# Weights of eight experts loaded during the attention, and whole-array products without a reader at both ends of it

**Profile.** One profiled execution on the slowest core, in us unless ns is written; L12 is line 12 of the kernel. 1 busy time (PEld: TensorE's weight loads), 2 busy tenths in 40 slices (PEclk: granted clock), 3 DMA queues, 4 the chain that ended last, 5 costly groups with the idle time before them and its releaser, 6 DMA issues. The chain is left out here.

```text
span 890.2 us, 16189 instructions
## 1 busy us (share of the span) xinstructions
PE 676.0 (76%) x4569; PEld 464.2 (52%) x4569; DVE 535.4 (60%) x1350; ACT 411.8 (46%) x795; POOL 347.5 (39%) x433
## 2 busy tenths in 40 slices
PE   1699999991355365999999999603958799689997
PEld 0232333330233234888888888502536578467775
DVE  4468887876784111566666666347994377763443
ACT  2589999851443232444444544302225454352222
POOL 4556563556777400456555555611220222010000
PEclk9999999855598677999999999856557999889999
DMA  5233333534878733454554554098640000000001
GB/s 190 65 96 96 125 108 119 186 119 137 240 220 250 222 94 88 128 159 141 157 157 147 152 153 129 1 336 256 242 177 1 0 1 0 0 1 24 14 9 47
DMA packets 98796, 106.69 MB, mean 120 GB/s; under 512 B 33717, under 2 KB 87050, under 8 KB 98080
## 3 DMA queue, kind: packets, MB, share of 16 engines
q1 hardware_dynamic: 85376, 77.82, 29.4%
q0 software_dynamic: 10752, 25.84, 7.9%
q10 hardware_dynamic: 2592, 2.10, 0.7%
HBM read 67.17 MB, written 47.13 MB: 128 GB/s over the span
## 5 line engine op out<-in xcount | busy, mean ns | idle before, releaser
L1190 POOL DMA_INDIRECT yt_dram<-XS,target x128 | 126.0, 984 | 148.5 <-ACT XS L1275 87.3
L444 ACT ACTIVATE probs<-ps 128x1024 f32<-128x1024 f32 x128 | 122.7, 1033 | 10.3 <-PE ps L387 10.2
L754 POOL DMA_INDIRECT xs_dram<-XS,slots x96 | 97.8, 1018 | 44.6 <-issue 28.0
L402 PE MATMUL ps<-probs,vals 128*32 128x256 f32 x1024 | 89.6, 426 | 1.9 <-DVE part L510 1.9
L651 PE MATMUL ps<-big,xh 128*128 x256 | 77.3, 302 | 6.8 <-issue 6.8
L652 PE MATMUL ps<-big,xh 128*128 x256 | 72.9, 285 | 0.0
L653 PE MATMUL ps<-big,xl 128*128 x256 | 71.1, 278 | 0.0
L1049 PE MATMUL ps<-shared_w,xt 128*128 128x384 f32 x64 | 33.1, 652 | 44.9 <-ACT xt L1083 44.9
L1284 DVE TENSOR_TENSOR xl<-ps,xh 128x512 fp32r<-128x512 f32 x64 | 44.2, 691 | 26.2 <-ACT xh L1254 24.0
L387 PE MATMUL ps<-q,k 32*128 32x256 f16 x512 | 53.5, 292 | 5.9 <-ACT probs L444 5.0
L651 PEld LDWEIGHTS ps<-big,xh 128*128 128x128 f32 x256 | 49.8, 195 | 14.8 <-issue 14.6
(11 more groups left out here) (273 smaller groups left out, 1781.1 us busy)
## 6 DMA issues: line engine op xcount, KB each, us to landing
XS<-xs_dram SPq DMA_DIRECT2D x128, 134.5 KB
parts_in<-yt_dram SPq DMA_DIRECT2D x16, 768.0 KB, 5.6
xs_dram<-xs_dram SPq DMA_DIRECT2D x32, 134.5 KB
split_dram<-split SPq DMA_DIRECT2D x16, 256.0 KB, 2.4
k<-split_dram SPq DMA_DIRECT2D x64, 64.0 KB, 2.3
q<-split_dram SPq DMA_DIRECT2D x64, 64.0 KB, 2.2
raw<-L_ffn_wg SPq DMA_DIRECT2D x32, 96.0 KB
raw<-L_ffn_wu SPq DMA_DIRECT2D x32, 96.0 KB
```

What stands on the lines that cost most here:

```text
L402: mm = nc.tensor.matmul(mix(r)[32 * j:32 * j + 32, mine // 2, :], vals[:, r4, k, mine, j, :], probs[:, w - k + j // 2, j % 2, k, :], start ...
L444: nc.scalar.activation(probs[:, w, :, :, :], scores(w % 2), ACT.Exp, scale=ALPHA).then_inc(exped, 1)
L754: nc.gpsimd.indirect_dma_start(out=c.xs_dram, out_offset=bass.IndirectOffsetOnAxis(ap=slots[:, t, j:j + 1], axis=0), in_=c.XS[:, t, :], in ...
L1190: nc.gpsimd.indirect_dma_start(out=c.yt_dram, out_offset=bass.IndirectOffsetOnAxis(ap=target[:, s // 2 % META, s % 2 * 2 + n:s % 2 * 2 + n ...
```

**Old kernel.**

- time, median of 3 runs: 890.32 us (887.89 to 892.06)
- profiled execution: its own time, and its span: 892.16 us, 890.2 us
- TensorE, matmul / weight load busy: 676.0 / 464.2 us
- VectorE, ScalarE, GpSimd busy: 535.4, 411.8, 347.5 us
- mean granted TensorE clock: 0.865
- moved by DMA: 106.69 MB, mean 120 GB/s

**Reference program.**

```python
def _L0_xattn_ref(q, k, v):
    ...
    qk = ALPHA * jnp.einsum('bhdq,bhdk->bhqk', qn, kn)
    sm = jax.nn.softmax(qk, axis=-1)
    out = jnp.einsum('bhqk,bhdk->bhdq', sm, vh)

def _L0_ffn_ref(hidden_states, gate_w, wg, wu, wd, sg, su, sd):
    ...
    scores = jax.nn.sigmoid(x @ gate_w)
    topk_w, topk_i = jax.lax.top_k(scores, TOP_K)
    ...
    g = jnp.einsum('td,edf->tef', x, wg)
    u = jnp.einsum('td,edf->tef', x, wu)
    act = jax.nn.silu(g) * u
    routed = jnp.einsum('tef,efd,te->td', act, wd, combine)
    ...
    shared = jax.nn.silu(hidden_states @ sg) * (hidden_states @ su) @ sd
    return routed + shared

x = x + jnp.tanh(g_xattn[0]) * _L0_xattn_ref(_layernorm(x, axis=-1), ctx_2048, ctx_2048)
x = x + jnp.tanh(g_ffn[0]) * _L0_ffn_ref(_layernorm(x, axis=-1), ...)
```

**Modification.** Experts 0 to 7 are loaded into a buffer of their own, one in each of the attention's steps 7 to 14, at the end of SyncE's work of the step, and rounded from there after the attention. The ring of three buffers serves experts 8 to 31: two are loaded at once, the third (expert 10) when expert 7 has been rounded. Room for the buffer comes from placing two small arrays inside `tmp`. TensorE gets products whose results nobody reads, over all 128 rows and columns: 8 of 128 columns in each of steps 3 and 4, and 4 of 256 columns in each of steps 16 to 20, behind unit 4 of 8. The hunks that pass the new buffer and its semaphore along are left out.

```diff
@@ -21,6 +21,7 @@
 EXPERTS, F_EXP, TOP, F_SH = 32, 96, 6, 192
 GROUP, TILES = 4, 3
 GF = GROUP * F_EXP
+EARLY = 8
 HID, QBLOCK, RANK = 1024, 64, 16
 
 
...
@@ -125,11 +126,11 @@
         made = sem("made")
         PART = 4
         loaded = [sem(f"loaded{n}") for n in range(NT // PART)]
-        bn = sb("bn", [P, NT, 6])
+        bn = scratch[:, 0, 0:6 * NT].rearrange("p (t n) -> p t n", t=NT)
         bn_ready, stats_ready, log_ready, vals_set = sem("bn_ready"), sem("stats_ready"), sem("first_log_ready"), sem("vals_set")
         gates_in = sem("gates_in")
         summed = sem("summed")
-        g_in = sb("g_in", [P, 4])
+        g_in = scratch[:, 1, 0:4]
         block = ctx.enter_context(nc.Block())
 
         @block.sync
...
@@ -227,6 +228,7 @@
         LATE = 3
         SLOTS = 4
         floored_ready = ctx_of_route.enter_context(nc.semaphore("floored_ready"))
+        early_in, early_clear = (ctx_of_route.enter_context(nc.semaphore(n)) for n in ("early_in", "early_clear"))
         route = route_parts(nc, ctx_of_route, c, i, floored_ready)
         x_ready = route.x_ready
         c.CT = sb("CT", [P, NT, KT, P])
...
@@ -246,6 +248,7 @@
         tmp = sb("tmp", [P, 3, D])
         part = sb("part", [P, 2, 2, D])
         mine_rows = sb("mine_rows", [P, 2])
+        early_raw = sb("early_raw", [P, EARLY, SLICE])
         c.X = sb("X", [P, NT, D])
         context_in = [sem("context_in0"), sem("context_in1")]
         xn_ready, square_ready, sums_ready = sem("xn_ready"), sem("square_ready"), sem("sums_ready")
...
@@ -317,7 +320,8 @@
                 sp.dma_start(x_dram[t], c.X[:, t, :]).then_inc(spilled, 16)
 
             route.prepare_sync(sp)
-            staggered(flat([(1, load_heads), (0, store), (AHEAD + 3, spill)]))
+            staggered(flat([(1, load_heads), (0, store), (AHEAD + 3, spill)])
+                      + [(AHEAD + 2, EARLY, lambda e: load_expert(sp, i, e, early_raw[:, e, :], early_in))])
             sp.wait_ge(spilled, 16 * (NT + 5))
 
         @block.gpsimd
...
@@ -348,6 +352,9 @@
                 last.then_inc(vals_ready, 16)
 
             staggered(flat([(2, high), (0, squares), (3, fill)]), 0, 7)
+            pool.wait_ge(vals_ready, 16 * 4)
+            nc.gpsimd.memset(early_raw[96:P, :, KT * 2 * F_EXP:], 0.0).then_inc(early_clear, 1)
+            pool.wait_ge(early_clear, 1)
             route.prepare_gpsimd(pool)
             staggered(flat([(3, fill)]) + [(AHEAD + 2, SUMMED, lambda t: add_parts(nc.gpsimd, pool, t))]
                       + flat([(2, high), (0, squares)]) + route.gpsimd(pool), 7, STEPS)
...
@@ -405,6 +412,17 @@
                     mm.then_inc(weighed, 1)
                 return of_tile
 
+            def keep_busy(t):
+                ch = (NT + t - 12) // 2
+                pe.wait_ge(route.s.exp_ready, ch + 1)
+                for n in range(2):
+                    for a in range(2):
+                        nc.tensor.matmul(c.ps[:, 7, 0:D], c.ones8[:, :], square[:, n, a, :], start=True, stop=True)
+
+            def keep_busy_early(t):
+                for n in range(8):
+                    nc.tensor.matmul(mix(0)[:, 0, 0:P], c.ones8[:, :], c.ones16[:, :], start=True, stop=True)
+
             scores_of_route, ranks_of_route, turns_of_route = route.tensor(pe)
             stages = []
             for w in range(UNITS):
...
@@ -412,9 +430,9 @@
                 if w == 1:
                     stages += scores_of_route
                 if w == 4:
-                    stages += ranks_of_route
+                    stages += ranks_of_route + [(NT, AHEAD, keep_busy)]
                 if w == 5:
-                    stages += flat([(0, sum_heads), (0, turn_context)]) + turns_of_route
+                    stages += [(AHEAD - 2, 2, keep_busy_early)] + flat([(0, sum_heads), (0, turn_context)]) + turns_of_route
             staggered(stages, 0, STEPS)
 
         @block.scalar
...
@@ -984,6 +1002,7 @@
         xt = route.xt
         silu = route.wide[:, EXPERTS * NT:].rearrange("p (r f) -> p r f", r=2)
         gated = silu
+        raw_of = lambda e: early_raw[:, e, :] if e < EARLY else raw[:, (e - EARLY + 1) % RAW, :]
         raw_in, clear, sw_in, padded = [sem(f"raw_in{n}") for n in range(RAW)], sem("clear"), sem("sw_in"), sem("padded")
         w_high, w_low = sem("w_high"), sem("w_low")
         y_stored = [sem("y_stored0"), sem("y_stored1")]
...
@@ -1004,10 +1023,10 @@
         def _(sp):
             sp.wait_ge(clear, 1)
             rows = []
-            for e in range(EXPERTS):
-                if e >= RAW:
-                    sp.wait_ge(w_low, e - RAW + 1)
-                load_expert(sp, i, e, raw[:, e % RAW, :], raw_in[e % RAW])
+            for e in range(EARLY, EXPERTS):
+                if e - EARLY >= RAW - 1:
+                    sp.wait_ge(w_low, max(EARLY, e - RAW + 1))
+                load_expert(sp, i, e, raw_of(e), raw_in[e % RAW])
                 if e >= EXPERTS - 8:
                     if e == EXPERTS - 8:
                         route.pad_sync_wait(sp)
...
@@ -1015,7 +1034,7 @@
                     rows[:] = values(nc, mybir.EngineType.SP, c.padding[0:1, first:first + 4], EXPERTS * REGION - P)
                     for row in rows:
                         sp.dma_start(c.xs_dram[bass.ds(row, P), :], c.xs_dram[EXPERTS * REGION:, :]).then_inc(padded, 16)
-                if e == 1:
+                if e == EARLY + 1:
                     for k in range(KT):
                         part = slice(P * k, P * (k + 1))
                         sp.dma_start(sw[:, k, 0:F_SH], i["L0_ffn_sg"][part, :]).then_inc(sw_in, 16)
...
@@ -1073,8 +1092,11 @@
         @block.scalar
         def _(act):
             def high(e):
-                act.wait_ge(raw_in[e % RAW], 48 * (e // RAW + 1))
-                nc.scalar.copy(W[:, e, 0:SLICE], raw[:, e % RAW, :]).then_inc(w_high, 1)
+                if e < EARLY:
+                    act.wait_ge(early_in, 48 * EARLY)
+                else:
+                    act.wait_ge(raw_in[e % RAW], 48 * ((e - EARLY) // RAW + 1))
+                nc.scalar.copy(W[:, e, 0:SLICE], raw_of(e)).then_inc(w_high, 1)
 
             def keep_x(t):
                 act.wait_ge(turned, t + 1)
...
@@ -1118,7 +1140,7 @@
         def _(dve):
             def low(e):
                 dve.wait_ge(w_high, e + 1)
-                nc.vector.tensor_tensor(W[:, e, SLICE:], raw[:, e % RAW, :], W[:, e, 0:SLICE].bitcast(F32),
+                nc.vector.tensor_tensor(W[:, e, SLICE:], raw_of(e), W[:, e, 0:SLICE].bitcast(F32),
                                         ALU.subtract).then_inc(w_low, 1)
 
             def multiply(t):
```

More of the change, by code:

```diff
@@ L117, in cleared_scope, with load_and_constants @@
     return sb, sem
-def load_and_constants(nc, c, i, ctx_in, context_in, vals):
+def load_and_constants(nc, c, i, ctx_in, context_in, vals, scratch):
     with ExitStack() as ctx:
@@ L282, in head_rows @@
             return slice(32 * head_of(w, j), 32 * head_of(w, j) + 32)
-        load_and_constants(nc, c, i, ctx_in, context_in, vals)
+        load_and_constants(nc, c, i, ctx_in, context_in, vals, tmp)
         def add_parts(with_engine, eng, t):
@@ L518, in _ @@
             staggered(flat([(AHEAD + 2, finish), (1, floor), (0, norm), (3, low), (2, scale)]) + first + second, 0, STEPS)
-        return route, STEPS
+        return route, STEPS, (early_raw, early_in)
 def norm_parts(nc, ctx, c, name, banks, start=0, keep=None, added=None):
@@ L968, in route_parts, with finish_dispatch @@
     return r
-def finish_dispatch(nc, c, i, route, begin):
+def finish_dispatch(nc, c, i, route, begin, early_raw, early_in):
     with ExitStack() as ctx:
@@ L1949, in flamingo @@
             c.position = early.enter_context(nc.sbuf_tensor("position", [P, P], F32))
-            route, begin = head_attention(nc, c, i, early, dram("split_dram", (NT, P, 4, D), F16), c.x_dram, c.ct_dram,
+            route, begin, early_experts = head_attention(nc, c, i, early, dram("split_dram", (NT, P, 4, D), F16), c.x_dram, c.ct_dram,
                                           c.xs_dram[EXPERTS * REGION:, :])
@@ L1953, in flamingo @@
             c.W = c.big[:, :].rearrange("p (e n) -> p e n", e=EXPERTS)
-            finish_dispatch(nc, c, i, route, begin)
+            finish_dispatch(nc, c, i, route, begin, *early_experts)
             expert_tiles(nc, c)
```

**Outcome.** Change in run time: -1.1%.

The changed kernel takes 881.65 us (median of 4 runs, 880.09 to 882.43) beside 891.07 us for the kernel before (median of 4, 887.89 to 892.06): ratio 0.9889, 95% interval 0.9851 to 0.9928. The profiled execution's span is 878.4 us, where it was 890.2 us. All ratios here are of fast runs alone, which leaves out three slower ones: 904.95 and 908.26 us of the kernel before, and 909.85 us of the kernel with products of 32 x 32.

The account below looks back on a forecast made before the run. TensorE and ScalarE, nearly tied, bound the attention (clock 0.50 in its last two steps); afterwards ScalarE's rounding waits for weight transfers. 890.3 - 3.5 (products) - 6 (early loads), about 880.5 us, range 872 to 887.

Parts of the forecast that it names:

- the time would fall to about 880.5 us: Whole kernel: 890.3 - 3.5 - 6, about 880.5 us; chance 0.80 of faster by over 0.5%, 0.14 within 0.5%, 0.06 slower.
- eight experts without a transfer behind the barrier bring 6 us, with VectorE as the next limit: After the attention: the first eight experts' part loses ScalarE's waits but keeps VectorE; 22 us become about 16, 6 us gained.
- the loads cost about nothing during the attention: During the attention: the early loads find DMA engines a third busy and cost about nothing.
- the whole-array products give back 8.5 us in the two slow steps and cost 5 us, net 3.5 us gained: Attention's last five steps: products show 1 us each, 5 us lost; holding the clock returns 8.5 us; net 3 to 4 gained.
- TensorE was not idle when the clock fell: Attention's last two steps, clock 0.50: TensorE was running mostly 32-row and 32-column products, its whole-array ones ended some steps before.
- an earlier end of the attention reaches the end of the kernel: From attention to kernel end: the sum took the products' 3.5 us off the kernel's time in full.
- the products in the third and fourth steps fall at a clock that is already full, and bring nothing: Steps 3 and 4: the products fall into idle time at an already full clock; effect nothing.
- the products need the whole array to act: Attention's last steps: the clock fell under mostly 32-row and 32-column products; added whole-array products, if they hold it, return 8.5 us.

**Why the prediction came out, and where it did not hold.**

The main cause: the early loads alone are the whole gain, as far as the runs can tell. With them and without any product the kernel took 880.78 us, ratio 0.9919 (0.9894 to 0.9944) to the kernel before; with the products and without the loads it took 890.81 us, ratio 1.0007 (0.9977 to 1.0036); with both 881.65 us.

The stage between the barrier behind the attention and the last output of the shared expert shows it in eight executions, in us (the experts count from 0; the load of expert 10 is the first that has to wait for the early eight):

| | barrier | barrier to load of expert 10 | barrier to last output | last output |
|---|---|---|---|---|
| before | 212.5 | 25.8 | 131.1 | 343.6 |
| before, second profile | 205.6 | 26.1 | 137.6 | 343.1 |
| products only | 208.2 | 25.3 | 135.5 | 343.7 |
| both (the change) | 207.0 | 19.0 | 124.5 | 331.5 |
| loads only | 205.6 | 19.2 | 126.6 | 332.2 |
| loads, products on 32 x 32 | 207.5 | 19.2 | 127.1 | 334.6 |
| loads only, 2.4 MB copied in 3 copies | 207.0 | 19.0 | 129.0 | 336.0 |
| both, 2.4 MB copied in 24 copies | 208.8 | 22.5 | 129.3 | 338.1 |

- **That the time would fall to about 880.5 us:** it is 881.65 us, but that it came so near is luck: two terms missed in opposite directions. The products, put at 3.5 us gained, brought nothing (ratio 1.0007); the loads, put at 6 us, brought 7.2 us by their ratio and 9.7 us by the medians. (The terms as written, 890.3 - 3.5 - 6, make 880.8 us and not 880.5.)
- **That eight experts without a transfer behind the barrier bring 6 us, with VectorE as the next limit:** the mechanism was right, the size rather too small. The load of expert 10, which VectorE's remainder of expert 7 releases, starts 19.0 to 19.2 us behind the barrier and not 25.3 to 26.1 us, some 6.6 us earlier. VectorE is busy for 9.56 of 10 us there, as forecast. The forecast counted 22 us that become 16, up to ScalarE's eighth rounding; up to this load both are 3 to 4 us longer, as it is VectorE that frees the buffer. The 15.76 us of ScalarE's idle time that it named were not to be won: only 4.0 of them lay behind the barrier. From the barrier to the last output the mean of the three rows without early loads is 134.7 us and of the three with them and without copies 126.1 us, 8.6 us less; the last outputs themselves differ by 10.7 us in the mean. In the time, the medians differ by 9.7 us (890.48 and 880.78 us), while the ratio of the loads alone stands for 7.2 us (5.0 to 9.4). Whether more than the 6.6 us was won, and by what, is open. One candidate is the 2.4 MB less in the queue, which the forecast took to cost nothing but the wait: put back in three large copies, they held the rounding of expert 10 back by some 3 us in the trace, but the time (883.83 us, ratio 0.9895) does not show a loss clear of the noise.
- **That the loads cost about nothing during the attention:** this held. With the loads alone they were issued from 87 to 153 us, and the steps kept their pace: five steps took 46.33 us there (from the routing score at 105.49 us on) and 46.30 us in the kernel before (from 106.45 us on).
- **That the whole-array products give back 8.5 us in the two slow steps and cost 5 us, net 3.5 us gained:** this step failed. The cost in the steps was right: with the clock at 1.00 the five steps took 49.6 us with them and 44.4 us without, 5.2 us. At the barrier it was 1.4 us (207.0 beside 205.6 us), as VectorE was the last engine at work in both, without a gap in its last 28 us. The gain was read from one execution as a property of the kernel. The same kernel, profiled again, kept 1.00 through these steps and took 9.34 and 8.48 us for them; with the early loads and no product it was the same. A fourth execution without products (loads and three large copies) lost it only in the last step, 12.3 us long. The five steps took 53.2, 44.4, 44.4 and 48.2 us in the four executions without the 20 products, mean 47.6 us, and 49.4 to 49.6 us in the four with them: on average of these few the products cost 2 us of the steps instead of bringing 3.5; the barriers came at 207.7 us in the mean without them and 207.9 us with them.
- **That TensorE was not idle when the clock fell:** it was. At 172.8 us, where the granted clock fell in the first profile, TensorE had been idle since 171.9 us, waiting for VectorE until 172.92 us. A wait of 0.91 us up to 163.77 us in the same trace had no fall behind it, so the wait alone does not explain it, and what made the clock fall stays open. The Trainium skill's page "TensorE: Matmul & The Clock Gate", section "What's actually happening", says of the warm-up at a kernel's start that the same kernel ran 6, 11 or 14 products at the lower clock from run to run. These traces agree on the start: the 512-column product at 25.6 to 25.8 us took 2.07 us in the first profile of the kernel before and 1.13 us in the second. In mid-kernel, too, the point varied here, as said.
- **That an earlier end of the attention reaches the end of the kernel:** this failed too, and weighs more. The two profiles of the kernel before have their barriers at 212.5 and 205.6 us and their last outputs at 343.64 and 343.14 us; with the products alone it was 208.2 and 343.69 us. In the second profile the shared expert's product of 384 columns took 2.93 us for four at half clock up to 262 us, in the first 1.56 us from 257 us on, and ScalarE's casts wait behind these products: the lead of 6.7 us at expert 10 was 4.1 us at expert 17, 2.3 us at the load of expert 24 and 0.5 us at the last output. That TensorE's clock takes the lead away is read from the traces; whether it must, or did by chance in these executions, was not settled.
- **That the products in the third and fourth steps fall at a clock that is already full, and bring nothing:** the second half held, the reason was not what the first profile shows. The granted clock read 1.00 up to 49 us, but a 512-column product took 2.07 us there and 1.12 us at 56 us, so TensorE was at its lower level. In other executions it was at the upper one by then: from 21.06 us on in the changed kernel, ahead of its first extra product (26.19 us), and at 25.77 us in the second profile of the kernel before, without any (1.13 us). With the products alone it was reached behind the first of them (1.03 us at 31.9 us), but whether they raised it is open. It did not matter: at 44 to 46 us, in the first step of the attention proper, the same product took 2.08 us again, with and without them.
- **That the products need the whole array to act:** open. With products of 32 x 32 the clock stayed up, as it did in two executions with none.

**What to carry to other kernels.**

Loads moved into a stretch whose DMA engines are a third busy paid here, and the gain had to be counted to the next limit (VectorE's remainder, 19 us behind the barrier), not to the end of ScalarE's wait. A slow stretch in one profile is a sample: before work is added to hold TensorE's clock, profile the unchanged kernel again, as the added work takes its time in every execution (5.2 us of TensorE's steps here) and the fall came only in some. Look, too, at which engine ends the stage: here VectorE did, and of the 5.2 us 1.4 us were left at the barrier. A time won ahead of a barrier should be followed to the end of the next stage before it is put in a sum.

**What the runs showed of the hardware that was not expected.**

- The profile's granted clock can be wrong at the start of a trace: it read 1.00 from 24 to 49 us while the products ran at half speed (2.07 us against 1.12 us for 512 columns). The Trainium skill warns, on the page "TensorE: Matmul & The Clock Gate", section "Seeing it yourself", that the recorded clock events are not fully reliable; this trace agrees, and the duration of a known product is the better witness. A stretch of the kernel before (columns as in the first stretches shown: length, busy time and instructions of TensorE, its weight loads, VectorE, ScalarE, GpSimd, then clock, DMA share, GB/s), and two of its products on TensorE's timeline:

```profile
34.00:49.00 15.00, 11.86 (x63) 4.21 (x64) 4.60 (x8) 8.58 (x12) 5.71 (x12) 1.00 0.31 98
```

```profile
45.95 2.08 PE L374 MATMUL ps<-square,ones 128*128 128x512 f32 x2
...
56.41 1.12 PE L374 MATMUL ps<-square,ones 128*128 128x512 f32 x2
```

- The same TensorE stream lost the clock at 172.8 us in one execution, in the last step in another, and kept it through both steps in two more.
- Large copies are not always free for the queue that issues them. Of three copies of 0.8 MB each, one behind the other, the first held SyncE's queue for 0.61 us, the second and third for 4.44 and 4.79 us; a load of 96 KB took some 0.45 us. Size alone is not the reason, then; what it was, no run here shows. The same bytes in 24 small copies took some 0.6 us each, held the queue for 3.4 us too long (231.28 against 227.9 us) and moved the kernel from 881.65 to 889.37 us, the share of the bytes and of the other loads that they delayed included.
